# Graph layer on one core: a merged comparison, wider additions and a third buffer of gathered rows in the edge stage

**Trace summary.** How to read it: one execution, slowest core, us unless ns; L and a number is a source line. 1 busy time by engine, 2 the same in 40 slices (tenths; PEclk the granted TensorE clock), 3 DMA queues, 4 the chain that set the end, 5 groups by cost and what they waited for, 6 DMA issues and landing times. The chain is left out here.

```text
span 2373.7 us, 35031 instructions
## 1 busy us (share of the span) xinstructions
PE 1814.1 (76%) x10022; PEld 1438.5 (61%) x10023; DVE 1259.5 (53%) x3894; ACT 821.0 (35%) x1704; POOL 1185.4 (50%) x1121
## 2 busy tenths in 40 slices
PE   4266666666657767787787698876499999999996
PEld 3254444455545444554554587765488888888885
DVE  7355454555545555555555376656844444444442
ACT  4122222222222222322222256573044444444442
POOL 1576676676776766676766000022034444444443
PEclk8578777877777897888888799955899999999998
DMA  7555555655555566656655265466512222222322
GB/s 242 177 188 191 188 190 163 205 181 194 186 189 187 183 199 204 203 195 201 203 195 184 87 210 179 166 200 238 195 38 46 47 48 45 45 45 45 47 46 33
DMA packets 142031, 356.40 MB, mean 150 GB/s; under 512 B 33130, under 2 KB 79625, under 8 KB 127611
## 3 DMA queue, kind: packets, MB, share of 16 engines
q0 software_dynamic: 66624, 157.12, 25.6%
q1 hardware_dynamic: 69068, 198.31, 23.6%
q10 hardware_dynamic: 6255, 0.10, 0.3%
HBM read 297.49 MB, written 57.94 MB: 150 GB/s over the span
## 5 line engine op out<-in xcount | busy, mean ns | idle before, releaser
L189 POOL DMA_INDIRECT gathered<-xn_rows,src_table x832 | 851.7, 1024 | 389.9 <-issue 261.4
L817 PE MATMUL bank<-edge_attr,dst_select 128*128 128x256 f32 x1664 | 543.5, 496 | 336.5 <-ACT edge_attr L731 169.9
L817 PEld LDWEIGHTS bank<-edge_attr,dst_select 128*128 128x128 f32 x1664 | 416.4, 257 | 459.5 <-issue 217.1
L621 DVE TENSOR_SCALAR dst_select<-iota_window,dst_partition 128x128 f32<-128x128 f32 x832 | 258.9, 312 | 466.5 <-DMA gathered<-xn_rows,src_table 384.6
L731 ACT ACTIVATE edge_attr<-edge_attr 128x2048 f32<-128x2048 f32 x104 | 198.6, 1910 | 758.4 <-DVE edge_attr L632 474.6
L1821 PE MATMUL bank<-rowsT_parts,expert_weights 128*128 128x256 f16 x3564 | 409.2, 274 | 10.1 <-issue 6.3
L1821 PEld LDWEIGHTS bank<-rowsT_parts,expert_weights 128*128 x3564 | 346.8, 98 | 59.0 <-issue 18.1
L632 DVE TENSOR_TENSOR edge_attr<-gathered,edge_attr 128x256 f32<-128x256 f32 x832 | 344.5, 415 | 0.0
L1782 POOL DMA_INDIRECT out<-expert_out,output_row_of_slot x108 | 183.3, 1697 | 301.6 <-ACTq L1880 279.1
L1927 DVE SCALAR_TENSOR_TENSOR gated<-bank,silu 128x512 f32<-128x512 f32 x216 | 120.7, 559 | 184.8 <-ACT silu L1866 173.6
L1834 PE MATMUL bank<-expert_weights,gated_parts 128*128 x1836 | 209.3, 273 | 0.4 <-DVE gated_parts L1935 0.4
(11 more groups left out here) (274 smaller groups left out, 1939.3 us busy)
## 6 DMA issues: line engine op xcount, KB each, us to landing
edge_attr<-in_edge_attr SPq DMA_DIRECT2D x104, 1024.0 KB
raw_weights<-in_L_ffn_w SPq DMA_DIRECT2D x32, 544.0 KB, 4.6
expert_weight_parts<-weight_parts SPq DMA_DIRECT2D x32, 544.0 KB, 3.1
expert_weights<-expert_weight_parts SPq DMA_DIRECT2D x8, 2176.0 KB, 25.2
gathered<-xn_rows,src_table POOLq DMA_INDIRECT x832
rows_in<-xn_rows SPq DMA_DIRECT2D x48, 128.0 KB
rows_in<-in_x SPq DMA_DIRECT2D x48, 128.0 KB
residual_rows<-residual_tile SPq DMA_DIRECT2D x48, 128.0 KB
```

The costliest lines, as they stand in the source:

```text
L189: pool.indirect_dma_start(out=k.GA[h][:, e, :], out_offset=None, in_=k.xn_d[:, :], in_offset=bass.IndirectOffsetOnAxis(ap=k.src[:, b, e:e ...
L621: dve.tensor_scalar(SEL[b % 3][:, e, :], k.iota[:, :], k.dstp[:, b, e:e + 1], None, ALU.is_equal)
L817: last = pe.matmul(WINP[j % 2][:, 0:C], SEL[j % 3][:, e, :], EA[j % 3][:, e, :], start=e == 0, stop=e == EK - 1)
```

**Timings so far.**

| | before |
|---|---|
| time, median of 3 | 2364.78 us |
| the profiled execution's own time | 2375.34 us |
| span of its profile | 2373.7 us |
| TensorE clock granted, mean | 0.853 |
| gather issues (first to last start) | 832, from 71.3 to 1307.7 us |
| one gather issue on POOL, min / median / max (mean) | 940 / 946 / 1364 ns (1024 ns) |
| one select (L621), mean of 832 | 312 ns |
| one addition (L632), mean of 832 | 415 ns |
| busy in the whole span: PE, DVE, ACT, POOL | 76%, 53%, 35%, 50% |

**Reference program.**

```python
xn = _layernorm(x, axis=-1)
msg = jax.nn.relu(xn[src] + edge_attr)          # 106250 x 256
agg = jnp.zeros_like(xn).at[dst].add(msg)       # 6250 x 256
...
q, k, v = jnp.split(xn @ W_qkv + b_qkv, 3)      # the mix, linear in the number of nodes
q = q - mean(q); k = k - mean(k); q2 = q * q; k2 = k * k
k2 = l2_normalize(k2 / sum(k2), nodes); q2 = l2_normalize(q2 / sum(q2), channels)
mix = (v + q2 @ (k2.T @ v) / sqrt(N)) @ W_out + b_out
```

**Modification.** The eight comparisons of a batch become one TENSOR_TENSOR over 128 x 1024 with both inputs broadcast, placed after the additions; it carries the wait on the older sum that stood before the additions. The eight additions of 256 columns become four of 512. A third buffer of gathered rows and its semaphore are added, so that POOL may start batch b when batch b-3 has been added, and POOL's wait for landed rows is gone. To make room, four groups of tiles of the second pass use the memory of tiles of the first.

```diff
+AHEAD = 3
...
-def gather(k, pool, b, h):
+def gather(k, pool, b, rows, done):
 
     for e in range(EK):
-        pool.indirect_dma_start(out=k.GA[h][:, e, :], out_offset=None, in_=k.xn_d[:, :],
-                                in_offset=bass.IndirectOffsetOnAxis(ap=k.src[:, b, e:e + 1], axis=0)).then_inc(k.g_in[h], 16)
+        pool.indirect_dma_start(out=rows[:, e, :], out_offset=None, in_=k.xn_d[:, :],
+                                in_offset=bass.IndirectOffsetOnAxis(ap=k.src[:, b, e:e + 1], axis=0)).then_inc(done, 16)
...
-    GA, g_in = k.GA, k.g_in
+    GA = [*k.GA, sb("gathered2", [128, EK, C], F32, st)]
+    g_in = [*k.g_in, sem("gathered_in2")]
...
-    Q2 = [sb(f"query_squared{h}", [128, C], F32, st) for h in two]
-    Q4 = sb("query_fourth", [128, C], F32, st)
-    Q2T = [sb(f"query_squaredT{h}", [128, CB, NP], F32, st) for h in two]
+    Q2, Q4 = K2[0:2], K2[2]
+    Q2T = [K4[h][:, :].rearrange("p (b n) -> p b n", b=CB) for h in two]
...
-    RT = [sb(f"residual_tile{h}", [128, C], F32, st) for h in two]
+    RT = KB
...
-    RUN = 2
...
+    ADDED = 2
...
         @block.gpsimd
         def _(pool):
             for b in range(1, NB):
-                if b % RUN == 0:
-                    pool.wait_ge(g_in[(b - 1) % 2], 16 * EK * ((b - 1) // 2 + 1))
-                if b >= 2:
-                    pool.wait_ge(added, b - 1)
-                gather(k, pool, b, b % 2)
+                if b >= AHEAD:
+                    pool.wait_ge(added, b - AHEAD + 1)
+                gather(k, pool, b, GA[b % AHEAD], g_in[b % AHEAD])
 
         @block.vector
         def _(dve):
-            def select(b, e):
-                dve.tensor_scalar(SEL[b % 3][:, e, :], k.iota[:, :], k.dstp[:, b, e:e + 1], None, ALU.is_equal)
+            def select(b):
+                if b > 1:
+                    dve.wait_ge(win_full, b - 2)
+                dve.tensor_tensor(SEL[b % 3][:, :, :], k.iota[:, :].unsqueeze(1).to_broadcast([128, EK, WIN]),
+                                  k.dstp[:, b, :].unsqueeze(2).to_broadcast([128, EK, WIN]), ALU.is_equal)
 
             def add(b):
-                ea, ga = EA[b % 3], GA[b % 2]
+                ea, ga = EA[b % 3], GA[b % AHEAD]
                 dve.wait_ge(ea_in[b % 3], 16 * (b // 3 + 1))
-                dve.wait_ge(g_in[b % 2], 16 * EK * (b // 2 + 1))
-                if b > 1:
-                    dve.wait_ge(win_full, b - 1)
-                for e in range(EK):
-                    if b + 1 < NB:
-                        select(b + 1, e)
-                    last = dve.tensor_tensor(ea[:, e, :], ga[:, e, :], ea[:, e, :], ALU.add)
+                dve.wait_ge(g_in[b % AHEAD], 16 * EK * (b // AHEAD + 1))
+                for e in range(0, EK, ADDED):
+                    last = dve.tensor_tensor(ea[:, e:e + ADDED, :], ga[:, e:e + ADDED, :], ea[:, e:e + ADDED, :], ALU.add)
                 last.then_inc(added, 1)
+                if b + 1 < NB:
+                    select(b + 1)
...
-            for e in range(EK):
-                select(0, e)
+            select(0)
```

More of the change, by code:

```diff
@@ L333, in _ @@
             pool.wait_ge(xn_st, 16 * (NG + 1))
-            gather(k, pool, 0, 0)
+            gather(k, pool, 0, k.GA[0], k.g_in[0])
         @block.vector
```

**After the run.** Change in run time: -6.1%.

The changed kernel takes 2222.05 us, the median of four runs (2212.61 to 2222.8), against 2364.45 us before (four runs): the ratio is 0.9389, with a 95% interval of 0.9362 to 0.9415. It is 142.4 us faster. The span of the profile fell by 153.5 us, from 2373.7 to 2220.2 us; the profiled execution of before was itself 10.6 us above the median of its kernel (2375.34 against 2364.78), so the traces overstate the gain a little.

The account below looks back on a forecast made before the run. The prediction took POOL's gather issues and wait for landed rows to bound the edge stage. It summed 120 + 65 - 15 for TensorE - 22 for absent relief to about 148 us saved: 2217 us, range 2188 to 2260.

Parts of the forecast that it names:

- POOL paces the stage: Edge stage: POOL's sixteen gather issues and its stand until the last has landed set the pace, 11.7 us a batch.
- The size of the wait: POOL's wait for landed rows: 2.3 us in each of 52 pairs of batches, 120 us given back without it.
- Its other total for the stage: Edge stage at 8 x 1.25 = 10.0 us a batch: saves about 170 us, or 120 with no relief of POOL's issues.
- What the third buffer is for: Gathered rows: a third buffer keeps POOL's wait on the additions from replacing the wait for landed rows; no size of its own.
- What holds POOL in the burst: DVE's burst: TENSOR_SCALAR selects lengthen POOL's issues from 0.94 to 1.29 us; a TENSOR_TENSOR may not collide; at most 65 us.
- The gain from fewer and merged VectorE instructions: POOL's issues beside DVE's burst: at most 65 us from shorter issues, less 22 us for relief that stays away.
- 22 us for doubt: Deduction in the sum for relief of POOL's issues in DVE's burst that stays away: 22 us.
- VectorE's own shorter time: DVE's selects and adds, 4.2 us a batch, become 2.4 plus 1.1 us: shortens latency and burst, not the cadence.
- TensorE as the next limit: Second pass: TensorE, busy 9.4 us a batch, turns some gain into waits, 10.3 us a batch rather than 10.0; costs 15 us.
- The way to a slower end: Edge stage: wide TENSOR_TENSOR holds POOL off, unpaced gathers crowd edge loads; 12 us a batch, about 2395 us; slower: chance 0.03.

**Why the prediction was right, and where it missed.**

The forecast was 2217 us, with 2188 to 2260 us as its range, and the kernel took 2222.05 us, 142.4 us less than before. The time fell because POOL (GpSimd), whose gather issues set the pace of the edge stage, no longer stands until the last rows it asked for have landed: with this wait alone put back, the kernel took 2348.1 us. The direction, the engine and this cause were forecast. The size came out near since several terms missed in opposite ways, which is luck.

**The main cause: POOL paces the stage, and its wait for landed rows was the loss. Right.** The forecast had POOL's issues bound the stage and its wait for landed rows before every second batch cost the time. With only this wait put back into the changed kernel it took 2348.1 us instead of 2222.05, so beside three buffers the wait is worth 126 us of the 142; with two buffers the kernel takes 2391.1 us with it and 2239.7 us without, 151 us. Before, POOL's row had 389.9 us idle; after, 260.6, nearly all of it the 0.30 us between issues.

**The size of the wait: the total about right, its parts not.** The forecast took 2.3 us a pair of batches, 120 us, for the standing. But 0.30 us of each is the spacing between issues that stays, and of its 52 waits (125.0 us) only 46, 100.9 us, ended with the landing; four, 19.9 us, ended with additions. Its other total for the stage, about 170 us at 10.0 us a batch, doesn't follow from its own figures either: 104 batches at 10.0 us are 196 us less than the 1236 us that the stage took. With the wait put back POOL stood 98.5 us more, 1.9 us a pair, and its issues took 30.4 us more. The second part was missed: the landing that releases POOL also releases VectorE, so the wait puts POOL's next issues into VectorE's burst of additions and comparisons.

**What the third buffer is for: wrong.** The forecast had the third buffer of gathered rows keep POOL's wait on the additions from replacing the wait for landed rows. With two buffers and no wait for landed rows the kernel took 2239.7 us, 17.7 us more than with three, and from the third batch on POOL never waited for additions at a batch's start. The additions of a batch are over long before POOL has issued the next one. Seven pauses of 2.3 to 2.9 us before the second issue of a batch made up 15.0 us of this. The kernel before has seven of them as well, 21.6 us, for which the forecast had no term; the trace gives no releaser for them. With the wait for landed rows in place, the third buffer is worth 42.9 us (2391.1 against 2348.1 us).

**What holds POOL in the burst: wrong, and the trace of before already spoke against it.** For the issues that take 1.29 us in place of 0.94 the forecast blamed the TENSOR_SCALAR comparisons and hoped that a TENSOR_TENSOR wouldn't collide. It is the other way round. An issue that begins while VectorE runs a TENSOR_TENSOR with two inputs in SBUF is held until that instruction ends: beside additions of 2048 columns, the start of an issue within the addition and its excess over 0.946 us add up to 2.16 us, within 0.05 us, in all 88 cases counted. In a row of TENSOR_SCALAR comparisons 160 issues were lengthened by 3.3 us in all, beside an instruction with an input in PSUM 78 issues by 0.1 us. One addition of 2048 columns in place of four of 512 raised POOL's busy time from 825.0 to 933.7 us and the kernel to 2328.0 us. Eight TENSOR_SCALAR comparisons in place of the merged one lowered them to 813.6 us and 2206.8 us. In the trace of before, a slow issue that began at 1016.68 us and the addition next to it already fitted: it took 1.29 us, 0.34 us more than a free one, which is the 0.33 us of one addition.

```profile
1016.53 0.28 DVE L621 TENSOR_SCALAR dst_select<-iota_window,dst_partition 128x128 f32<-128x128 f32 x1
...
1016.73 0.42 DVE L632 TENSOR_TENSOR edge_attr<-gathered,edge_attr 128x256 f32<-128x256 f32 x1
```

It began 0.05 us ahead of the addition, in a comparison, as most slow issues of the interleaved burst did; whether the comparison helps to hold it there stays open. The comparisons of 0.42 us in place of 0.28, which the forecast took for a sign of the collision, cost nothing: the next instruction starts 0.20 us after them as after the others (1017.59 and 1017.79 us). The Trainium skill, GPSIMD Engine Reference, section "1. Specifications", states that GpSimd has contention with VectorE instructions "in a 2-port perf mode or with two SBUF inputs"; by that rule, which the runs bear out for two inputs (108.7 us more busy time), the additions were suspects, and so was a merged TENSOR_TENSOR. The Trainium skill, SBUF — State Buffer, section "Who interferes with whom", infers that a tensor_tensor doesn't stall the generation of descriptors; for these gathers, whose row numbers lie in SBUF, the issue of 2.63 us beside the wide addition shows otherwise, and the measurement decides.

**The gain from fewer and merged VectorE instructions: too large, for another reason, and not a gain by itself.** The forecast gave 65 us for POOL's shorter issues less 22 us for doubt, 43 us; POOL's busy time fell by 26.7 us. Beside the old wait, with two buffers, VectorE's part (the merged comparison and the four wider additions) made the kernel 26 us slower (2391.1 us). A released issue then falls into an instruction of 512 or 1024 columns, but by the traces that made its issues only 6.9 us longer in all; another 6.6 us are longer standing, and the cause of the rest stays open. Without the wait, with three buffers, it gives 34.0 us (2256.0 us without it, 2222.05 with it), and POOL's busy time fell by 36.8 us (861.8 to 825.0). The merging itself costs 15 us, so the order and width of the instructions give 49 us (2256.0 against 2206.8 us with TENSOR_SCALAR comparisons behind four additions). The likely reason is that the additions then stand apart, in 2.4 us in place of an interleaved 4.25 us, so that fewer issues meet one: between 120 and 1120 us 235 were longer than 1.0 us with the old burst, 124 with the new order. No run separates the order from the width. VectorE's own shorter time gave little, if anything, as forecast: the fall of POOL's busy time covers the 34.0 us, and VectorE waited for gathered rows for 467.9 us even after.

**TensorE as the next limit: wrong.** The forecast had TensorE hold up the second pass of the mix, at 10.3 us a batch, and charged 15 us for it. TensorE was busy 105.0 of 120 us there, yet POOL kept 0.30 us between issues in both passes and was busy 91.9 us in the second, 91.7 in the first. The stage runs at 10.4 us a batch, (1151.7 - 71.3) / 104, because eight issues at a mean of 0.992 us plus 0.30 us make 10.3 us.

**The way to a slower end: its first half is real.** The forecast feared that the wide comparison holds POOL off and that unpaced gathers crowd the loads of edge rows. A TENSOR_TENSOR with two broadcast inputs does hold POOL, by 0.46 us where an issue falls into it. It doesn't happen often: of 96 issues that began while it ran, 19 were held, each 0.6 us after its start, as the others began together with it. Unpaced gathers hardly crowded the edge loads; these landed in 5.4 us (median), against 5.2 us with the wait put back.

**What to carry to other kernels.**

Where one engine's gather issues set the pace, as POOL's did here, a wait on its queue is paid in full (126 us here): ask what data hazard the wait guards, and whether another wait already covers it (here the one on the additions, at a cost of 17.7 us even with two buffers). A wait released by the event that also releases VectorE lines the two up, so a change of VectorE's instructions was worth 34 us without that wait and cost 26 us with it: judge such parts together (the two cases differed in the number of buffers too, and no run separates this). Beside GpSimd's DMA issues, keep VectorE instructions with two SBUF inputs short (one of 2048 columns in place of four of 512 cost 106 us), and try TENSOR_SCALAR in place of a merged TENSOR_TENSOR, even if VectorE is busy for longer: here its comparisons took 173.6 us in place of 129.9, and the kernel 15.3 us less.

**What was not expected of the hardware.**

- A gather issue of 0.94 us grew to as much as 3.06 us beside an addition of 2048 columns of two SBUF inputs. The hold follows the single instruction in progress, not VectorE's load. An issue that began ahead of the burst's first addition isn't held (0.33 us ahead, and 85 of 85 up to 0.95 us ahead of the wide addition or together with it), while inside an interleaved burst one that begins 0.05 us ahead of an addition is. That it is the reading of the row indices from SBUF that waits would fit, but no run here separates it.
- With two buffers in turn POOL pauses for 2.3 us or more before the second issue of a batch every 14 batches: seven times, in each of three kernels, 15 to 29 us in all beyond the spacing. With three in turn the pauses are absent. The cause stays open; the timeline gives no releaser for them.
